# Patch copies into contiguous columns, the first rows put by ScalarE, and a new order of issue, in a vision and text transformer with experts

## The diff under test

- The image buffers go from three to two and keep only 48 partitions. Both half patches are now copied into a further pair of buffers, `rowed`, in which the 98 patches of one pixel column lie next to each other; the matmuls read these. The right halves are copied by ScalarE, the left ones by ScalarE for images 1 to 3 and by VectorE for image 0. Image 2 can be loaded once image 0 is copied.
- The class token and its position come with the other positions into partition 98, VectorE's one add makes them ready, and ScalarE copies rows 96 to 98 into `h` for all images. The DMA of the class token's rows is gone.
- The maxima take 8 rows of `qst` from row 96 on in place of 2 from row 112 on, written by ScalarE (8 x 792 elements) in place of a copy (8 x 198) and a DMA. The second score matmul goes over 104 rows in place of 114.
- SyncE loads the convolution and image 0 first and the first projection weights after image 1; ScalarE's queue loads tokens and positions ahead of the small vectors.
- The table loads are calls of their own in ScalarE's list, no longer inside `hidden`, so that other calls can stand between the load and the activation.
- The lists of all engines are ordered anew over the whole kernel; the diff shows the beginnings of some.

```diff
...
@@ -42,7 +42,7 @@
 
 
 PARTS = 3 * 2 * HD
-GUARD = 112
+GUARD = 3 * 2 * HD
 STACK_DMAS = 16 * 9
 STACKS = 3
 
...
@@ -96,20 +96,19 @@
     RIGHT = 64
     ROWS = RIGHT + RW
     TP = GRID * GRID // 2
-    BUFS = 3
-
-    img = [nc.alloc_sbuf_tensor_at(f"emb_img{q}", [ROWS, GRID, IMG], F32, offset=C.room_at + (BUFS - 1 - q) * GRID * IMG * 4)
-           for q in range(BUFS)]
+    BUFS, ROWED = 2, 2
+
+    room = GRID * IMG * 4
+    img = [nc.alloc_sbuf_tensor_at(f"emb_img{q}", [RW, GRID, IMG], F32, offset=C.room_at + (1 + q) * room) for q in range(BUFS)]
+    rowed = [nc.alloc_sbuf_tensor_at(f"emb_rowed{q}", [ROWS, HP, 2, TP], F32, offset=C.room_at + q * room // 2) for q in range(ROWED)]
     w = ph.sb("w", [ROWS, HP, D])
-    pos = ph.sb("pos", [TP, 2, D])
-    conv_bias = ph.sb("conv_bias", [TP, D])
-    first = ph.sb("first", [1, 2, D])
-    cls = ph.sb("cls", [1, NB, D])
...
@@ -135,9 +134,12 @@
 
     square_bank, x_bank, small_bank, patch_bank = C.bank[0:2], C.bank[4], C.bank[5], C.bank[7]
 
-    def left_half(n):
-        return img[n % BUFS][:, :, :].rearrange("p g (q x) -> p (g q) x", x=PT)[:, :, 0:HP]
-
+    def patch_columns(n, c, at):
+        rows = img[n % BUFS][:, 7 * c:7 * c + 7, :].rearrange("p g (q x) -> p x g q", x=PT)
+        return rows[:, at:at + HP, :, :]
+
+    def by_column(q, r, c):
+        return rowed[q][r:r + RW, :, c, :].rearrange("p x (g q) -> p x g q", g=7)
 
     def load_convolution(half):
...
-        if n == 1:
-            sp.wait_ge(set_up, GAP_ZERO)
-        elif n < BUFS:
-            sp.wait_ge(gap_zero, 1 + n // 2)
-        else:
-            sp.wait_ge(embedded, 2 * (n - BUFS) + 2)
+        if n >= BUFS:
+            sp.wait_ge(copied, 2 * (n - BUFS) + 2)
+            if n == BUFS:
+                sp.wait_ge(first_copied, 2)
+            else:
+                sp.wait_ge(left_copied, 2 * (n - BUFS))
         load_rows(n, 0, GRID, loaded[n])
 
     def load_rows(n, low, high, landed):
@@ -180,22 +182,38 @@
 
     def load_positions():
         position = A["L0_tok_pos_embed"][0]
-        act.dma_start(first[:, 0, :], A["L0_tok_cls_token"][0]).then_inc(first_in, 16)
-        act.dma_start(first[:, 1, :], position[0:1, :]).then_inc(first_in, 16)
-        act.dma_start(pos[:, :, :], position[1:NT, :].rearrange("(c p) d -> p c d", c=2)).then_inc(pos_in, 16)
-        act.dma_start(conv_bias[:, :], row(A["L0_tok_conv_b"], TP)).then_inc(pos_in, 16)
+        act.dma_start(pos[0:TP, :, :], position[1:NT, :].rearrange("(c p) d -> p c d", c=2)).then_inc(pos_in, 16)
+        act.dma_start(conv_bias[0:TP, :], row(A["L0_tok_conv_b"], TP)).then_inc(pos_in, 16)
+        act.dma_start(conv_bias[TP:CP, :], A["L0_tok_cls_token"][0]).then_inc(pos_in, 16)
+        for c in range(2):
+            act.dma_start(pos[TP:CP, c, :], position[0:1, :]).then_inc(pos_in, 16)
 
     def right_halves(n):
-        patches = img[n % BUFS][:, :, :].rearrange("p g (q x) -> p (g q) x", x=PT)
+        if n >= ROWED:
+            act.wait_ge(embedded, 2 * (n - ROWED) + 2)
...
             act.wait_ge(rest_loaded if n == 0 and c == 1 else loaded[n], 48)
-            act.activation(patches[RIGHT:ROWS, TP * c:TP * c + TP, 0:HP], patches[0:RW, TP * c:TP * c + TP, HP:PT],
-                           ACT.Copy).then_inc(copied, 1)
+            act.activation(by_column(n % ROWED, RIGHT, c), patch_columns(n, c, HP), ACT.Copy).then_inc(copied, 1)
+
+    def left_halves(n):
+        act.wait_ge(loaded[n], 48)
+        act.wait_ge(gap_zero, 2)
+        if n >= ROWED:
+            act.wait_ge(embedded, 2 * (n - ROWED) + 2)
+        for c in range(2):
+            act.activation(by_column(n % ROWED, 0, c), patch_columns(n, c, 0), ACT.Copy).then_inc(left_copied, 1)
+
+    def first_left_halves():
+        dve.wait_ge(gap_zero, 2)
+        for c in range(2):
+            dve.wait_ge(rest_loaded if c else loaded[0], 48)
+            dve.tensor_copy(by_column(0, 0, c), patch_columns(0, c, 0)).then_inc(first_copied, 1)
 
     def store_cls():
         act.wait_ge(set_up, H_ZERO)
-        act.wait_ge(cls_ready, 1)
-        act.dma_start(C.h[TP:TP + 1, :, 0, :], cls[:, :, :]).then_inc(cls_out, 16)
+        act.wait_ge(pos_ready, 1)
+        act.activation(C.h[96:CP, :, 0:2, :], pos[96:CP, :, :].unsqueeze(1).broadcast_to([CP - 96, NB, 2, D]), ACT.Copy)\
+           .then_inc(cls_out, 1)
 
     def copy_squares(s):
...
@@ -243,14 +259,14 @@
         dve.wait_ge(seq, done[0])
 
     def zero_gap(n):
-        dve.memset(left_half(n)[32:64, :, :], 0.0).then_inc(gap_zero, 1)
+        dve.memset(rowed[n][32:64, :, :, :], 0.0).then_inc(gap_zero, 1)
 
...
@@ -312,20 +328,17 @@
                       .then_inc(done_turning, 1)
 
     def position_and_cls():
-        dve.wait_ge(first_in, 32)
-        dve.tensor_tensor(cls[:, :, :], first[:, 0:1, :].broadcast_to([1, NB, D]),
-                          first[:, 1:2, :].broadcast_to([1, NB, D]), ALU.add).then_inc(cls_ready, 1)
-        dve.wait_ge(pos_in, 32)
-        dve.tensor_tensor(pos[:, :, :], pos[:, :, :], conv_bias[:, :].unsqueeze(1).broadcast_to([TP, 2, D]),
+        dve.wait_ge(pos_in, 80)
+        dve.tensor_tensor(pos[:, :, :], pos[:, :, :], conv_bias[:, :].unsqueeze(1).broadcast_to([CP, 2, D]),
                           ALU.add).then_inc(pos_ready, 1)
 
     def add_position(n):
         if n == 0:
             dve.wait_ge(set_up, H_ZERO)
-            dve.wait_ge(pos_ready, 1)
+            dve.wait_ge(cls_out, 1)
         dve.wait_ge(embedded, 2 * n + 2)
         dve.tensor_tensor(C.h[0:TP, n, 0:2, :], patch_bank[0:TP, 0:2 * D].rearrange("p (c d) -> p c d", c=2),
-                          pos[:, :, :], ALU.add).then_inc(added, 1)
+                          pos[0:TP, :, :], ALU.add).then_inc(added, 1)
 
     def copy_known(s):
         known = 2 << s
@@ -346,9 +359,13 @@
         if c == 0 and n >= 1:
             pe.wait_ge(added, n)
         pe.wait_ge(copied, 2 * n + c + 1)
+        if n == 0:
+            pe.wait_ge(first_copied, c + 1)
+        else:
+            pe.wait_ge(left_copied, 2 * (n - 1) + c + 1)
         for x in range(HP):
             mm = pe.matmul(patch_bank[0:TP, c * D:(c + 1) * D],
-                           img[n % BUFS][:, 7 * c:7 * c + 7, x:x + PT * (GRID - 1) + 1:PT], w[:, x, :],
+                           rowed[n % ROWED][:, x, c, :], w[:, x, :],
                            start=(x == 0), stop=(x == HP - 1))
...
@@ -541,14 +558,11 @@
         stack_query(i, 1, Q_LO)
         stack_keys(i, 0, K_LO)
 
-    def store_guard(i):
-        p, q = i % 2, i % STACKS
-        sp.wait_ge(g_ready, i + 1)
-        sp.dma_start(qst[q][GUARD:GUARD + 2, :, :].bitcast(F32), gmax[p][:, :].bitcast(F32)).then_inc(guarded[p], 16)
-
     def first_rstd(i):
         p = i % 2
         pool.wait_ge(var, 2 * i + 2)
+        if i >= 1:
+            pool.wait_ge(rstd, i)
         C.pool_step(pool.tensor_tensor(ve[:, :], mv[p][:, :, 1], C.eps[0:CP, 0:2], ALU.add))
         if i >= 2:
...
@@ -736,23 +752,31 @@
         act.activation(zT[p][:, :], out_bank[:, z_cols], ACT.Identity, scale=C.by_column[:, 2, l:l + 1],
                        bias=C.by_column[:, 3, l:l + 1]).then_inc(z_ready, 1)
 
+    def gelu_table(i):
+        act.preload_act_table_set("gelu_and_others")
+
+    def exponential_table(i):
+        act.preload_act_table_set("natural_log_exp_and_others")
+
     def hidden(i):
         p, l = i % 2, i // NB
-        act.preload_act_table_set("gelu_and_others")
         act.wait_ge(up, i + 1)
         if i >= 2:
             act.wait_ge(down, i - 1)
         for f in range(2):
             act.activation(mid[p][:, f, :], up_bank[:, f * NTP:(f + 1) * NTP], ACT.Gelu,
                            bias=C.by_column[:, 4 + f, l:l + 1]).then_inc(gelued, 1)
-        act.preload_act_table_set("natural_log_exp_and_others")
 
     def guard(i):
-        p, k = i % 2, i // 2
+        q4 = i % STACKS
         act.wait_ge(gT, i + 1)
-        if i >= 2:
-            act.wait_ge(guarded[p], 16 * k)
-        act.activation(gmax[p][:, :], av_bank[0:HEADS, turned_cols], ACT.Copy).then_inc(g_ready, 1)
+        if i >= STACKS:
+            act.wait_ge(s_sum, 8 * (i - STACKS) + 8)
+        else:
+            act.wait_ge(C.set_up, FIRST_REST + 2 * i + 1)
+        act.activation(qst[q4][GUARD:GUARD + HEADS, :, :],
+                       av_bank[0:HEADS, turned_cols].unsqueeze(1).broadcast_to([HEADS, PAIRS, NTP]), ACT.Copy)\
+           .then_inc(g_ready, 1)
 
     def round_first_experts():
         act.wait_ge(C.tail_weights, 16 * TAIL_LOADS)
@@ -767,12 +791,12 @@
         c_, g = u // PAIRS, u % PAIRS
         nk = KROWS[c_]
         if u == 0:
-            pe.wait_ge(guarded[p], 16 * k + 16)
+            pe.wait_ge(g_ready, i + 1)
         if 8 * i + u >= 2:
             pe.wait_ge(exped, 8 * i + u - 1)
         for j in range(2):
             mm = pe.matmul(score_bank[u % 2][0:nk, j * NTP:(j + 1) * NTP],
```

(182 more changed lines are left out.)

1041 lines of the change are left out of this document (516 added, 525 removed).

## The computation

```python
# P=16, GRID=14, NPATCH=196, DIM=128, HEADS=8, DEPTH=4
patches = x.reshape(B, 3, GRID, P, GRID, P)
patches = patches.transpose(0, 2, 4, 1, 3, 5).reshape(B, NPATCH, 3 * P * P)
tok = patches @ conv_w + conv_b
cls = jnp.broadcast_to(cls_token, (B, 1, DIM))
h = jnp.concatenate([cls, tok], axis=1) + pos_embed
for i in range(DEPTH):
    y = layernorm(h, ln1_w[i], ln1_b[i])
    qkv = (y @ qkv_w[i] + qkv_b[i]).reshape(B, NTOK, 3, HEADS, hd)
    qkv = qkv.transpose(2, 0, 3, 1, 4)
    q, k, v = (qkv[0], qkv[1], qkv[2])
    attn = jax.nn.softmax(jnp.einsum('bhnd,bhmd->bhnm', q, k) * scale, axis=-1)
    o = jnp.einsum('bhnm,bhmd->bhnd', attn, v)
    h = h + (o.transpose(0, 2, 1, 3).reshape(B, NTOK, DIM) @ proj_w[i] + proj_b[i])
    y = layernorm(h, ln2_w[i], ln2_b[i])
    y = jax.nn.gelu(y @ fc1_w[i] + fc1_b[i], approximate=False)
    h = h + (y @ fc2_w[i] + fc2_b[i])
h = layernorm(h, norm_w, norm_b)
# 77 text rows with tree positions are appended to the 197 rows; then joint
# linear attention with an MLP, and 8 experts of which each row takes 2
```

## Baseline

| what | before |
|---|---|
| median of 3 runs | 365.69 us (362.32 to 374.68) |
| the profiled execution's own time | 367.32 us |
| span of its slowest core (core 6) | 365.5 us |
| spans of its 8 cores | 357.5 to 365.5 us |
| granted TensorE clock, mean, core 6 (all cores) | 0.956 (0.956 to 1.000) |
| TensorE busy (share of the span) | 326.0 us (89%) |
| VectorE busy | 265.8 us (73%) |
| ScalarE busy | 210.9 us (58%) |
| GpSimd busy | 111.3 us (30%) |
| share of the chain that ended last: TensorE, SyncE's queue, DMA | 42%, 10%, 9% |

### Profiler output for the unedited kernel

How to read it: one execution, slowest core, us unless ns; L and a number is a source line. 1 busy time by engine, 2 the same in 40 slices (tenths; PEclk the granted TensorE clock), 3 DMA queues, 4 the chain that set the end, 5 groups by cost and what they waited for, 6 DMA issues and landing times.

```text
span 365.5 us, 8071 instructions; the slowest of 8 cores (357.5 to 365.5 us)
## 1 busy us (share of the span) xinstructions
PE 326.0 (89%) x2879; PEld 265.9 (73%) x2879; DVE 265.8 (73%) x937; ACT 210.9 (58%) x431; POOL 111.3 (30%) x199
## 2 busy tenths in 40 slices
PE   0778998999899998989889879989899899999995
PEld 0768894876777676757767667776677799998994
DVE  6426646676887778858667766977866789999993
ACT  3114442677977987978568756766635245534431
POOL 8110110223252224552352241365665503110000
PEclk9976998699999999999889989999999999999999
DMA  6981732444515321121021112000000303041400
GB/s 123 144 125 49 209 105 73 123 112 97 177 36 149 76 64 41 34 69 47 24 69 62 35 42 70 1 4 2 1 2 1 126 0 126 2 140 17 125 16 17
DMA packets 31410, 24.98 MB, mean 68 GB/s; under 512 B 6138, under 2 KB 30051, under 8 KB 30857
## 3 DMA queue, kind: packets, MB, share of 16 engines
q1 hardware_dynamic: 30891, 24.28, 25.8%
q10 hardware_dynamic: 478, 0.17, 0.2%
HBM read 14.01 MB, written 0.60 MB: 40 GB/s over the span
## 4 chain that ended last, share of the span: by engine, by line
PE 42%; issue 17%; SPq 10%; POOL 9%; DMA 9%; DVE 8%; ACT 3%; POOLq 0%; DVEq 0%
PE bank L1459 7%; PE bank L1468 7%; SPq L528 6%; DMA kst<-att_parts 4%; PE bank L786 3%; PE bank L1219 3%; SPq L521 3%; DMA h<-emb_cls 3%; PE bank L803 3%; PE bank L824 3%; PE bank L774 2%; PE bank L350 2%; DVE att_xm L671 2%; DMA emb_img<-in_x_dram 2%; DVE att_negm L595 2%
## 5 line engine op out<-in xcount | busy, mean ns | idle before, releaser
L595 DVE TENSOR_REDUCE att_negm<-bank 99x2 f32<-99x394 f32 x128 | 68.8, 560 | 16.4 <-PE bank L786 15.7
L701 ACT ACTIVATE att_E<-bank 99x396 f32<-99x396 f32 (+1 forms) x128 | 59.0, 500 | 19.5 <-PE bank L774 17.1
L786 PE MATMUL bank<-kst,qst 112*99 112x396 f32 x128 | 50.1, 416 | 7.5 <-DMA kst<-att_parts 5.0
L774 PE MATMUL bank<-qst,kst 114*99 114x198 f32 (+1 forms) x256 | 49.7, 291 | 0.8 <-DMA qst<-att_gmax 0.3
L774 PEld LDWEIGHTS bank<-qst,kst 114*99 114x99 f32 (+1 forms) x256 | 37.4, 177 | 6.6 <-DMA qst<-att_gmax 1.9
L350 PE MATMUL bank<-emb_w,emb_img 112*98 112x128 f32 x128 | 25.7, 370 | 11.2 <-DMA emb_w<-in_L_tok_conv_w_dram 11.2
L786 PEld LDWEIGHTS bank<-kst,qst 112*99 112x99 f32 x128 | 21.4, 175 | 19.0 <-DMA kst<-att_parts 8.5
L350 PEld LDWEIGHTS bank<-emb_w,emb_img 112*98 112x98 f32 x128 | 24.3, 270 | 11.3 <-DMA emb_w<-in_L_tok_conv_w_dram 11.2
L552 POOL TENSOR_TENSOR att_ve<-att_mv,eps 99x2 f32<-99x2 f32 x16 | 3.4, 212 | 92.4 <-DVE att_mv L609 92.4
L803 PE MATMUL bank<-att_E,vblk 98*32 98x198 f32 (+1 forms) x512 | 28.6, 341 | 0.2
L803 PE MATMUL bank<-att_E,oblk 98*32 98x198 f32 (+1 forms) x512 | 28.5, 340 | 0.0
(11 more groups left out here) (218 smaller groups left out, 812.6 us busy)
## 6 DMA issues: line engine op xcount, KB each, us to landing
qst<-att_parts SPq DMA_DIRECT2D x48, 99.0 KB, 2.6
kst<-att_parts SPq DMA_DIRECT2D x96, 49.5 KB, 2.4
tail_spread<-weights_dram SPq DMA_DIRECT2D x4, 1096.0 KB, 5.8
emb_img<-in_x_dram SPq DMA_DIRECT2D x9, 196.0 KB, 8.0
tail_ew<-in_L_ffn_w_dram SPq DMA_DIRECT2D x1, 1024.0 KB
tail_ew<-in_L_ffn_w_dram SPq DMA_DIRECT2D x2, 512.0 KB
emb_img<-in_x_dram SPq DMA_DIRECT2D x6, 98.0 KB, 4.8
layers_w_qkv<-in_L_tok_qkv_w_dram SPq DMA_DIRECT2D x1, 576.0 KB
```

Source lines behind the costliest of these rows:

```text
L595: dve.tensor_reduce(negm[p][:, c_, g::PAIRS], src, AX.X, ALU.max, negate=True).then_inc(maxed, 1)
L701: act.activation(E[c_][0:nk, g, :, :], score_bank[u % 2][0:nk, 0:2 * NTP].rearrange("p (j t) -> p j t", j=2), ACT.Exp, scale=HD ** -0.5).t ...
L774: mm = pe.matmul(score_bank[u % 2][0:nk, j * NTP:(j + 1) * NTP], kst[q4][0:GUARD + 2, j, g, c_ * CP:c_ * CP + nk], qst[q4][0:GUARD + 2, g, :],
L786: pe.matmul(max_bank[u % 2][0:CP, 0:2 * NTP], qst[q4][0:GUARD, g, c_ * CP:(c_ + 1) * CP], kst[q4][0:GUARD, :, g, :], start=True, stop=True ...
```

## Timing with the edit

The kernel now needs 0.87% more time.

The changed kernel takes 368.38 us (median of 20 runs, 366.25 to 371.85), the one before 365.93 us (20 runs). The ratio is 1.0087 with a 95% interval of 1.006 to 1.0113: slower by 0.9%, where 353.5 us was forecast. In some executions of every kernel a die runs at a lower clock and takes longer; the ratios leave these out, the medians don't.

The account below looks back on a forecast made before the run. TensorE, busy 89% of the span, bounds the layers; transfers and a chain through all engines bound the first 30 us. Gains of 6, 3, 1 and 3 us less 1 us were summed as 12 us off 365.7: 353.5 us, range 346 to 362.

Parts of the forecast that it names:

- Class token: At the start: its 10.54 us DMA leaves the chain, so item 0's statistics wait only for its embedding; 3 us gain.
- Embedding matmuls: In the embedding: contiguous copies bring 128 matmul calls from 0.20 towards 0.137 us each; 8 us of TensorE, counted as 6.
- DMA of the maxima: At TensorE's weight loads: the DMA goes, with 1.9 us idle behind it and 16 fewer SyncE issues; 1 us gain.
- Added copies: On ScalarE and VectorE: half-image copies and ScalarE's larger maxima copy, both engines having slack; 1 us charged.
- New order and clock: In the layers: the new order may close some remaining gaps, and fewer gaps may mean less low clock; 3 us gain.
- The rival in the forecast: Left-half copies delay first embeddings, image transfers swallow the start's gain, order opens gaps in layers; 364 us, within 2% (0.20).

## Review

### Why the prediction was wrong

**Main cause.** The measured outcome, 0.9% slower in place of 3.4% faster, is made by three places in GpSimd's new list. There GpSimd fills buffers or adds whole rows while VectorE runs normalising steps that TensorE waits for next. With GpSimd's calls moved at these places and all else as changed, the kernel took 361.0 us, ratio 0.9852 to the kernel before, against 1.0087: 2.3%, some 8.6 us by the ratios and 7.4 us by the medians. That turns the small loss into a gain of 1.5%; the other 7 us or so that the forecast was short of lie in its other terms. One place is at the start (the fills of the stacks, put behind the reciprocal root of the first item, image 0 in layer 0; 0.7% by itself), two behind the layers (the attention sums of images 0 and 1, 1.6% together). Beside GpSimd two normalising steps took 3.71 us in place of 0.60, and three took 2.34 and 2.33 us in place of 0.86.

**How a step of 1.5 us costs more than 1.5 us.** The two places behind the layers hold VectorE up by 3.0 us and TensorE waits 1.4 and 1.6 us for it, yet moving them gave 1.6%, some 5.8 us of the slowest core's time, and 4.2 us from the last MLP product to the last expert product in the medians of the cores. TensorE's clock goes with it: in 250 to 280 us it had 0.83 to 0.94 of full speed in all eight cores of the change, and 1.00 in all eight with the two calls moved. At about 0.9 over 30 us that is worth up to 3 us, an estimate from these two numbers. At the start TensorE was idle for 4.45 us on the slowest core, and it ran at 1.2 GHz from 26 to 32 us. Over the 152 core spans of 19 of the 20 runs of the change, a core with a mean clock higher by 0.01 was shorter by 2.5 us (a fitted line). The cores' mean clock fell from 0.982 to 0.968 between the two profiles, so some 3.5 us of the time go with the clock; this share is a fit, not an experiment.

**Class token, forecast 3 us.** The forecast took the DMA of the class token's row off the path. The mechanism was right: item 0's statistics started at 20.5 us in place of 24.3 us. The gain was given back within 7 us, 3.1 us of it beside the fills and 1.2 us in GpSimd's add of epsilon: the first transpose started at 27.5 us, before at 26.9 us. With the fills back in front it started at 24.8 us, against 26.6 us in the change (medians of the eight cores).

**Embedding matmuls, forecast 6 us.** The contiguous copies were to bring them from 0.20 us each to 0.137 us. This term was too large: TensorE's busy time in them fell by 2.4 us, from 25.7 to 23.3 us. The pace does improve where the clock is at 2.4 GHz: 16 of these records took 1.96 us and 16 took 1.91 us, before 2.93 us. But the first 32 took 6.42 us, 0.20 us each as before, and 64 that ran in part or wholly under the low clock took 13.05 us, again 0.20 us each. The forecast took the pace of another group of matmuls for all of them.

**DMA of the maxima, forecast 1 us.** Its removal was put down as a gain, and none shows in the waits: the weight loads on that buffer stood idle for 6.6 us before and for 9.2 us after, 3.4 us of them behind ScalarE's wider copy (0.82 us in place of 0.31 us). The forecast had no term for the shorter stack of rows: the second score matmuls went from 49.7 to 45.4 us of TensorE's busy time.

**Added copies, charged 1 us.** This was far too small, as "both engines have slack" (ScalarE and VectorE) is true only over the span. ScalarE's half-image copies take 1.52 us each in place of 0.85 us, and 14 of them stand in the first 50 us, ahead of calls that TensorE waits for. With the changed operations in the old order the kernel took 373.7 us, 2.5% over the kernel before; its first MLP product came at 76.1 us, 5.0 us later, and TensorE had waited 4.6 and 2.3 us behind these copies on the slowest core. The forecast had 9 us of gain for the operations together. That the copies make the whole cost wasn't tried.

**New order and clock, forecast 3 us.** This is the step that failed with the main cause: it counted the order as a gain alone (fewer gaps, less of the low clock) and had no loss for calls that the order puts side by side. The clock went the other way, from 0.982 to 0.968. The order hid two large parts. Against the 373.7 us of the same operations in the old order, the new order with the three GpSimd places mended took 361.0 us (ratios 1.0251 and 0.9852), and from the first MLP product of the layers to the last it needed 182.9 us in place of 188.4 us (read with the ending in the old order in both). It lost 2.3% of that again where VectorE and GpSimd collide. The rival in the forecast (new gaps, 364 us) was right in that the order opens gaps, but placed them in the layers, while one lies ahead of the first transpose and two behind the layers, and it put the time below that of the kernel before. The forecast's terms also add up to 353.7 us, not to 353.5 us, which changes nothing.

**The ports of the two engines.** The Trainium skill, GPSIMD Engine Reference, section 1 (Specifications), says that GpSimd shares its SBUF interfaces with VectorE, with contention for VectorE's instructions in a two-port mode or with two SBUF inputs. The Trainium skill, VectorE: DVE Perf Modes, section Mode 2×_2P, names `tensor_scalar` with source and result in SBUF as an operation that reads one tensor through both read ports. The traces agree with both: the steps that stretched are `tensor_scalar` from SBUF to SBUF, here in float32, two of them 0.60 us alone and 3.71 us beside GpSimd's fills. That the port is the reason was not isolated; the runs show that GpSimd's work beside the step is.

### What to carry to other kernels

When an order of issue is changed, look in the timeline at what GpSimd does during each VectorE step from SBUF to SBUF that TensorE waits for. Here a row of fills or of row-wide sums beside it cost most of the length of that work (3.1 and 1.5 us), and TensorE's clock on top. Slack of an engine over the span says nothing of the first 50 us: price added copies against the first item's path, and take the pace of a matmul from rows of the same stretch.

### What the hardware showed unexpectedly

- Two VectorE steps of 99x128 float32 elements, 0.60 us alone, took 3.71 us beside six GpSimd fills in a row: VectorE came through only about when the sixth was done, not between two of them. GpSimd's fills of `qst` kept their 0.76 us. The other way round also occurs: GpSimd's add on 99x2 elements took 1.42 us in place of 0.20 us while VectorE copied weights and guard rows, and ended with the last of these copies; it stayed at 1.50 us with the fills put elsewhere.
- The same reordering copy of 48x784 float32 elements took 1.52 us on ScalarE and 0.81 us on VectorE. ScalarE's copy within the row layout of before took 0.85 us.
- The first 32 matmul records of the embedding ran at 0.20 us each although the granted clock of that stretch is given as 1.00; the next 16, behind 20 us, took 0.12 us each. What held the first ones was not tried.
- TensorE's waits of 1.4 and 1.6 us, 13 us apart (258.0 to 259.4 and 270.8 to 272.4 us on core 1), went with a lower clock in all eight cores; without them it stayed at 1.00. On core 1 the low clock came only behind the second, from 273 us on.
